# Two wide attentions: V in column halves of TensorE under a streaming P^T, row totals from a ones matrix

## The edit

The attentions of layers 0 and 3 get a function of their own, unrolled over 64 heads. V (64 columns) is now the stationary operand, and P^T streams, up to 512 columns at a time; head 2g writes partitions 0 to 63 of the result, head 2g+1 partitions 64 to 127. A ones matrix of 64 columns, as stationary operand, meets the same P^T tiles, so that each row total stands in all 64 partitions of its head. VectorE inverts that whole tile, 128 x 512, and multiplies. The result comes out with features on partitions, so the turning and its copy go; Wo is applied without the gate, the 8 groups of a batch add up in PSUM, and the gate is applied when a batch is added to x. V has no columns of ones. In layer 3 GpSimd cuts the four tiles of a head in one go after its last exponential.

```diff
@@ -388,28 +388,18 @@
 def values_by_parts(core, name, w, width):
 
     nc = core.nc
-    loaded, vps, va, vd, v_ones, w_high, w_split, h_high, h_split = (signal(core, n) for n in (
-        "loaded", "v_psum", "v_by_act", "v_by_dve", "v_ones", "w1_high", "w1_split", "h_high", "h_split"))
-    v, dv, C = core.v, width // HEADS, 512
+    loaded, vps, va, vd, w_high, w_split, h_high, h_split = (signal(core, n) for n in (
+        "loaded", "v_psum", "v_by_act", "v_by_dve", "w1_high", "w1_split", "h_high", "h_split"))
+    v, C = core.v, 512
     jobs = [(t, c) for t in range(NT) for c in range(width // C)]
     with ExitStack() as ctx:
         tmp = lambda n, dt=F32: ctx.enter_context(nc.sbuf_tensor(f"{n}_{name}", [P, width], dt))
         w_sb, w_hi, w_lo = tmp("wv"), tmp("wv_high", F32R), tmp("wv_low", F32R)
         ps = ctx.enter_context(nc.psum_tensor(f"v_ps_{name}", [P, 4, C], F32))
-        heads = C // dv
-        head_columns = lambda t, h, n: v[:, t, h * (dv + 1):(h + n) * (dv + 1)]\
-            .rearrange("p (h e) -> p h e", e=dv + 1)
-        out_of = lambda t, c: head_columns(t, c * heads, heads)[:, :, 0:dv]
-        bank = lambda n: ps[:, n % 4, :].rearrange("p (h c) -> p h c", c=dv)
+        bank = lambda n: ps[:, n % 4, :]
         columns = lambda c: slice(c * C, (c + 1) * C)
         tokens = lambda b: slice(b * S, (b + 1) * S)
         with nc.Block() as block:
...
-                        act.activation(out_of(t, c), bank(n), ACT.Copy).then_inc(va.sem, 1)
+                        act.copy(v[:, t, columns(c)], bank(n)).then_inc(va.sem, 1)
...
-                        dve.tensor_copy(out_of(t, c), bank(n)).then_inc(vd.sem, 1)
-    stage_ends(core, loaded=16, v_psum=len(jobs), v_by_act=len(jobs) // 2, v_by_dve=len(jobs) // 2, v_ones=2,
...
+def wide_attention(core, layer, causal, wq, wk, wo, bo):
...
+    G, DV, SCALE = 8, 64, 64 ** -0.5
+    NG, NJ = B * G, B * HEADS
+    QR = 5
...
+        q_st, q_b = tmp("q_parts", [P, QR, S], F32R), tmp("q_parts_b", [P, QR, S], F32R)
+        k_a, k_b = tmp("k_parts_a", [P, 4, S], F32R), tmp("k_parts_b", [P, 4, S], F32R)
+        pt = tmp("probs_t", [P, 4, Q, S])
+        rz = tmp("z_inverse", [P, S])
+        nm = tmp("neg_max", [P, 2, Q])
+        tick = tmp("tick", [P, 1])
+        ctx_t = tmp("ctx_t", [P, S])
+        yg = rz[:].rearrange("p (q d) -> p q d", q=Q)
+        s_ps, p_ps = psum("s_ps", [P, 2, S]), psum("p_ps", [P, 2, S])
+        qk_ps, o_ps, z_ps, y_ps = (psum(n, [P, S]) for n in ("qk_ps", "o_ps", "z_ps", "ya_ps"))
+
...
+        STEPS_OF = ((), (0,), (1,), (2, 3))
...
+                def select(j):
+
+                    pool.wait_ge(*probs((j + 1) * Q))
+                    pool.tensor_tensor(tick[:], core.zeros[:, 0:1], core.zeros[:, 0:1], ALU.add)
+                    for i in range(Q):
+                        own = pt[:, j % 4, i, i * P:(i + 1) * P]
+                        last = pool.affine_select(out=own, in_=own, compare_op=ALU.is_ge, fill=0.0, base=0,
+                                                  pattern=[[1, P]], channel_multiplier=-1)
+                    last.then_inc(masked.sem, 1)
+                    pool.wait_ge(*masked(j + 1))
+
...
+                def scores(j, i):
+                    if i == 0:
+                        pe.wait_ge(*q_made(j + 1))
+                        pe.wait_ge(*k_high(j + 1))
+                    if i == 1 and j:
+
+                        pe.wait_ge(*max_placed(j))
+                    if j or i >= 2:
+                        pe.wait_ge(*neg_max(j * Q + i - 1))
+                    mm = pe.matmul(s_ps[:, i % 2, 0:keys(i)], q_st[:, j % QR, i * P:(i + 1) * P], k_a[:, j % 4, 0:keys(i)],
+                                   start=True, stop=True)
+                    if causal:
+                        mm = pe.matmul(s_ps[:, i % 2, i * P:(i + 1) * P], core.ident_bf[:], core.mask[:], start=False,
+                                       stop=True, skip_group_check=True)
+                    mm.then_inc(s_full.sem, 1)
+
+                def turn_max(j):
+
+                    pe.wait_ge(*neg_max((j + 1) * Q))
+                    pe.matmul(turned, nm[:, j % 2, :], core.ident[:], start=True, stop=True).then_inc(max_turned.sem, 1)
+
+                def scores_t(j, i):
+                    if j or i >= 2:
+                        pe.wait_ge(*probs(j * Q + i - 1))
+                    into = p_ps[:, i % 2, seen(i)]
+                    pe.matmul(into, k_a[:, j % 4, i * P:(i + 1) * P], q_st[:, j % QR, seen(i)], start=True, stop=False)
+                    if i == 0:
+                        pe.wait_ge(*k_made(j + 1))
+                        pe.wait_ge(*max_placed(j + 1))
+                    pe.matmul(into, k_b[:, j % 4, i * P:(i + 1) * P], q_b[:, j % QR, seen(i)], start=False, stop=True)\
+                      .then_inc(probs_full.sem, 1)
+
+                def times_v(g, c):
+
+                    if c == 0:
+                        pe.wait_ge(*ctx_made(g))
+                    pe.wait_ge(*(masked(2 * g + 2) if causal else probs((2 * g + 1) * Q + c + 1)))
+                    for h in range(2):
+                        j = 2 * g + h
+                        f = (in_batch(g) * 2 + h) * DV
+                        mm = pe.matmul(o_ps[half(h), seen(c)], core.v[:, batch(g) * Q + c, f:f + DV], pt[:, j % 4, c, seen(c)],
+                                       start=c == 0, stop=c == Q - 1, skip_group_check=True)
+                    if c == Q - 1:
+                        mm.then_inc(o_full.sem, 1)
+                    if c == 0:
+                        pe.wait_ge(*z_inverse(g))
+                    for h in range(2):
+                        mm = pe.matmul(z_ps[half(h), seen(c)], core.ones[:, 0:DV], pt[:, (2 * g + h) % 4, c, seen(c)],
+                                       start=c == 0, stop=c == Q - 1, skip_group_check=True)
+                    if c == Q - 1:
+                        mm.then_inc(z_full.sem, 1)
+
+                def project_out(g):
+                    pe.wait_ge(*ctx_made(g + 1))
+                    if in_batch(g) == 0:
+                        pe.wait_ge(*y_gated(batch(g)))
+                    for q in range(Q):
+                        mm = pe.matmul(y_ps[:, q * P:(q + 1) * P], ctx_t[:, q * P:(q + 1) * P], wo_sb[:, in_batch(g), :],
+                                       start=in_batch(g) == 0 and q == 0, stop=in_batch(g) == G - 1,
+                                       skip_group_check=True)
+                    mm.then_inc(y_full.sem, 1)
+
+                def window(j):
+
+                    g = (j - 3) // 2
+                    has_v = j >= 3 and g < NG
+                    chunk = 0 if j % 2 else 2
+                    if j < NJ:
+                        scores(j, 0)
+                    if 1 <= j <= NJ:
+                        turn_max(j - 1)
+                    if has_v:
+                        times_v(g, chunk)
+                    for i in range(1, Q):
+                        if i == 3 and j < NJ:
+                            pass
+                        for k in STEPS_OF[i]:
+                            if k == 3 and j < NJ:
+                                scores(j, 3)
+                            if 1 <= j <= NJ:
+                                scores_t(j - 1, k)
+                        if i < 3 and j < NJ:
+                            scores(j, i)
+                        if i == 2 and has_v:
+                            times_v(g, chunk + 1)
+                    if j % 2:
+                        if j >= 5:
+                            project_out((j - 5) // 2)
+                        if (j + 3) // 2 < NG:
+                            project((j + 3) // 2, 0, k_made(j + 3))
+                    else:
+                        if j // 2 + 1 < NG:
+                            project(j // 2 + 1, 1, q_made(j + 4))
+
...
+                def exps(j, i):
+                    act.wait_ge(*probs_full(j * Q + i + 1))
+                    if i == 0 and j >= 4:
+                        act.wait_ge(*z_full((j - 4) // 2 + 1))
+                    act.activation(pt[:, j % 4, i, seen(i)], p_ps[:, i % 2, seen(i)], ACT.Exp).then_inc(probs.sem, 1)
+
...
+                def place_max(j):
+
+                    dve.wait_ge(*max_turned(j + 1))
+                    tiles = lambda a: a.rearrange("p (t c) -> p t c", t=Q)
+                    dve.tensor_tensor(tiles(q_b[max_rows(j), j % QR, :]), turned.unsqueeze(1).broadcast_to([Q, Q, P]),
+                                      tiles(core.own_tile[0:Q, :]), ALU.mult).then_inc(max_placed.sem, 1)
+
+                def invert(g):
+                    dve.wait_ge(*z_full(g + 1))
+                    if g and in_batch(g) == 0:
+                        dve.wait_ge(*x_added(batch(g)))
+                    dve.reciprocal(rz[:], z_ps[:]).then_inc(z_inverse.sem, 1)
+
+                def normalise(g):
+                    dve.wait_ge(*o_full(g + 1))
+                    dve.wait_ge(*z_inverse(g + 1))
+                    if g:
```

(215 more changed lines are left out.)

## The computation

```python
b, s, _ = x.shape                                    # 4, 512
q = (x @ Wq).reshape(b, s, H, DH)                    # H, DH = 16, 64
k = (x @ Wk).reshape(b, s, H, DH)
v = (x @ Wv).reshape(b, s, H, DH)
scores = jnp.einsum('bqhd,bkhd->bhqk', q, k) * SCALE
attn = jax.nn.softmax(scores, axis=-1)
out = jnp.einsum('bhqk,bkhd->bqhd', attn, v).reshape(b, s, H * DH)
return out @ Wo + bo
```

## Where the time went without the edit

| | |
|---|---|
| time, median of 3 runs | 2645.41 us (2642.78 to 2648.21) |
| span of the profiled execution | 2641.0 us, TensorE at a mean granted clock of 0.906 |
| TensorE (PE), matmuls | 2212.1 us busy, 84% |
| its weight loads (PEld) | 1799.8 us, 68% |
| VectorE (DVE), ScalarE (ACT), GpSimd (POOL) | 1782.9, 1272.8, 688.4 us |
| product with V, L734 | 4608 matmul instructions, 645.1 us busy, idle before them 2.1 us |
| turning of the result, L745, layers 0 and 3 | 256 instructions, 38.5 us busy |
| row maxima, L923 | 768 instructions, 424.0 us busy |

### Its profile

How to read it: one execution, slowest core, us unless ns; L and a number is a source line. 1 busy time by engine, 2 the same in 40 slices (tenths; PEclk the granted TensorE clock), 3 DMA queues, 4 the chain that set the end, 5 groups by cost and what they waited for, 6 DMA issues and landing times. The chain is left out here.

```text
span 2641.0 us, 43928 instructions
## 1 busy us (share of the span) xinstructions
PE 2212.1 (84%) x12924; PEld 1799.8 (68%) x12924; DVE 1782.9 (68%) x3742; ACT 1272.8 (48%) x2392; POOL 688.4 (26%) x1601
## 2 busy tenths in 40 slices
PE   6699999996899599999689998469859999997052
PEld 5588888885677388888557776248648888886051
DVE  3466666664999477777579996559936777774233
ACT  3455555553788344444345554335535666663030
POOL 0411111101321433333221210024343333330415
PEclk8899999997999699999789998679979999997586
DMA  3000000000220000000021100024200000000072
GB/s 112 24 8 8 8 8 8 8 2 10 97 71 16 8 4 4 4 4 2 11 83 50 45 24 1 6 78 151 92 25 13 10 10 10 10 4 1 31 207 65
DMA packets 81230, 88.17 MB, mean 33 GB/s; under 512 B 16028, under 2 KB 64727, under 8 KB 80983
## 3 DMA queue, kind: packets, MB, share of 16 engines
q1 hardware_dynamic: 77816, 78.79, 9.5%
q0 software_dynamic: 3328, 8.33, 1.0%
HBM read 75.34 MB, written 11.80 MB: 33 GB/s over the span
## 5 line engine op out<-in xcount | busy, mean ns | idle before, releaser
L734 PE MATMUL o_ps<-v,probs_t 128*128 (+1 forms) x4608 | 645.1, 277 | 2.1 <-POOL probs_t L646 1.8
L848 ACT ACTIVATE probs_t<-p_ps 128x512 f32<-128x512 f32 (+3 forms) x768 | 362.1, 489 | 582.3 <-PE p_ps L716 350.8
L734 PEld LDWEIGHTS o_ps<-v,probs_t 128*128 128x128 f32 x4608 | 599.1, 192 | 50.9 <-issue 28.4
L923 DVE TENSOR_REDUCE neg_max<-s_ps 128x1 f32<-128x512 f32 (+3 forms) x768 | 424.0, 553 | 165.6 <-PE s_ps L695 112.6
L692 PE MATMUL s_ps<-k_parts_a,q_parts 128*128 128x512 f32 (+3 forms) x768 | 319.4, 417 | 41.8 <-ACT k_parts_a L842 17.1
L706 PE MATMUL p_ps<-q_parts,k_parts_a 128*128 128x512 f32 (+3 forms) x768 | 301.5, 396 | 0.1
L1475 DVE TENSOR_TENSOR a_low_e<-weighed_e,a_high_e 128x512 fp32r<-128x512 f32 (+1 forms) x324 | 268.9, 830 | 0.3
L644 POOL TENSOR_TENSOR tick<-zeros 128x1 f32<-128x1 f32 x512 | 113.6, 222 | 489.9 <-ACT probs_t L848 486.3
L79 PE MATMUL up_ps<-h_high_e,w_high_e 128*128 128x512 f32 (+1 forms) x520 | 210.2, 404 | 19.7 <-DVE h_low_e L1499 19.1
L1416 ACT CAST a_high_e<-weighed_e 128x512 fp32r<-128x512 f32 (+1 forms) x324 | 199.4, 615 | 51.2 <-DVE weighed_e L1470 49.1
L934 DVE TENSOR_TENSOR q_parts_b<-o_ps,own_tile 4x512 fp32r<-4x512 f32 x128 | 87.1, 680 | 196.8 <-PE o_ps L723 196.8
(11 more groups left out here) (287 smaller groups left out, 4253.2 us busy)
## 6 DMA issues: line engine op xcount, KB each, us to landing
g_slot_e<-g_rows SPq DMA_DIRECT2D x66, 512.0 KB, 3.9
wq_slot<-l_wq SPq DMA_DIRECT2D x80, 64.0 KB, 1.8
slots_in<-zeros SPq DMA_DIRECT2D x8, 512.0 KB, 7.4
wk_slot<-l_wk SPq DMA_DIRECT2D x64, 64.0 KB, 1.9
w_slot_e<-l_w SPq DMA_DIRECT2D x16, 256.0 KB, 2.9
se_xb<-slots_in SPq DMA_DIRECT2D x16, 256.0 KB, 3.3
se_w<-l_w SPq DMA_DIRECT2D x16, 256.0 KB, 3.4
slots_out<-se_y POOLq DMA_DIRECT2D x16, 256.0 KB, 3.4
```

What stands on the lines that cost most here:

```text
L734: mm = pe.matmul(o_ps[:, h % 2, i, 0:PV_COLS], pt[:, h % 2, c, i * P:(i + 1) * P], core.v[:, batch(g) * Q + c, bass.ds((in_batch(g) * hpg ...
L848: act.activation(pt[:, h % 2, i, seen_by(i)], p_ps[:, i % 2, seen_by(i)], ACT.Exp)\
L923: dve.tensor_reduce(nm[:, h % 2, q:q + 1], s_ps[:, i % 2, 0:keys(q)], AX_X, ALU.max, negate=True)\
```

## A guess before measuring

TensorE was taken to bound both wide attentions; +35 us for the streamed product and +227 us of TensorE idling behind the reciprocal, together about +260 us, gave 2905 us, between 2780 and 3120.

## Timing with the edit

New time over old: 1.177, so slower.

The changed kernel takes 3110.81 us (median; 3108.45 to 3114.17) against 2644.1 us for the kernel before: a ratio of 1.177, 95% interval 1.175 to 1.179, 467 us slower. The profiled execution spans 3110.9 us at a mean granted clock of 0.847, where it was 0.906.

The account below looks back on a forecast made before the run.

Parts of the forecast that it names:

- the reciprocal from two small ones: VectorE, once a pair: 6.8 ns an element from two short reciprocals, so an estimated 3.6 us for 512 elements.
- gaps of 3.3 and 3.8 us a pair: TensorE idle before the product with V in layers 0 and 3, 32 pairs each, waiting for VectorE: +227 us.
- 35 us dearer: Streamed product with V and totals on TensorE: about 93 us added, turning (38.5) and breaks (about 20) saved, +35 us left.
- The one in which the halves don't overlap: Product with V: column halves don't overlap in f32, 330 us on top of the gap's cost, near 3200 us; no separate chance.
- The opposite one: Reciprocal near a plain pass, 0.7 us, and halves overlapping without loose ends: 2600 us; faster by over 0.2% had 0.07.

## Looking back

### Why the direction was right and the size too small

**The main cause.** The changed kernel is 467 us slower (3111 against 2644) because a 3.36 us reciprocal on VectorE, once for each pair of heads, stands in front of a product that TensorE can't start before it. With a plain copy in its place, 0.69 us (the division is then left out), the kernel took 2810 us: 301 us of the 467 hang on that one instruction. They are not all waiting. With the reciprocal and its wait kept, and the wait only filled with useless matmuls, the kernel took 2964 us, 147 us less: TensorE's granted clock, which in the changed kernel falls from 1.00 to 0.50 inside the gap, stayed at 1.00. A pass of 512 columns in f32r took 0.63 us behind the gap and 0.40 elsewhere, and a key tile of the product (V and ones for both heads, eight passes) 3.61 us instead of 1.86.

**The wait.** The prediction extrapolated the reciprocal from two small ones, 171 ns for 4 elements and 252 for 16, to 3.6 us for 512, and it took 3.36. The Trainium skill, in "VectorE: DVE Perf Modes" (First, the fixed hardware budget), says that VectorE divides by iteration, with a repeat count of 8, and gives no duration. The trace agrees that it is no plain pass: 3.36 us against 0.69 for a multiply of the same size, 4.9 times as long. The prediction gave TensorE gaps of 3.3 and 3.8 us a pair, the time by which VectorE's chain outlasts the work that TensorE has left; they measured 2.65 to 2.67 in layer 0 and 2.77 in layer 3, 171 us in all instead of 227. Here the order on VectorE had been read incompletely. The low part of q (what is left of q when its rounded part is taken off) stands in the chain too, another 0.69 us, and TensorE meets the chain twice: 1.05 us (1.28 in layer 3) before a projection that shares a PSUM bank with that low part, and then the gap before the product. Both gaps together are 3.7 and 4.05 us a pair, close to what had been put into one.

**The missing term.** The sum had no price for the clock. The profile before shows 1.00 through both attentions, with TensorE busy 100 of 100 us, and 0.74 in stretches where it was busy 63 or 64 of 100, so the sign was there. What a gap costs is its length plus the slow passes behind it: here 2.7 us of gap brought 1.75 us for the key tile behind it and some 0.9 us for the six passes after that, 2.6 us in all. This term, 147 us by the kernel with the filled gap, is most of the 206 us between the 2905 us forecast and the 3111 measured. No other term stood for it, and 3111 is only 9 us inside the range's upper end of 3120: that the range held is in good part luck.

**The second, small wait.** The projections of q and k now share one PSUM bank, where there had been two, so each waits until VectorE has made the low parts: in the changed kernel 95 us before the one and 30 us before the other, the starts of the layers included. The prediction hadn't seen this wait. With the low part put before the last row maxima on VectorE, in the kernel with the copy, the time fell from 2810 to 2738 us, 72 us, although 34 us of waiting moved in front of the product with V. Of the 94 us that are then left over the kernel before, the two waits that remain (before the projection and before the product with V) make an estimated 57 us: 0.46 us a pair in layer 0 and 1.31 in layer 3. The product itself makes some 13 us, as told next. The other 24 us were not taken apart.

**The product itself.** The prediction had it 35 us dearer, with the two column halves overlapping but a pass apart. A slip is in that sum: its row of 0.92 us for eight passes makes 7.4 us for 64 and 4.6 for 40, not 6.8 and 4.3, and with these the term is about 7 us. The halves overlap almost fully: eight passes of 512 columns take 1.87 us in two halves and 3.57 when both heads are put in one half, which made the kernel 345 us slower. Less its waits, a pair of heads takes 16.8 us in layer 0 and 13.4 in layer 3 (in the kernel with the copy and the low part put first), against 16.4 and 13.3 before: some 13 us for 32 pairs of layer 0, next to nothing in layer 3. So the product with V gained nothing: four key tiles of 1.87 us, 7.5 us a pair in layer 0, half of them for the totals, against 7.4 us for the old passes of 96 columns under four stationary tiles.

**The rivals.** The one in which the halves don't overlap, put at 3200 us, would have added about what putting both heads in one half added, and is refuted by that run. The opposite one, a reciprocal at the pace of a plain pass, is refuted by its 3.36 us; but even with a copy of 0.69 us the kernel was 6% slower than before, and with the low part put first as well still 3.5%, so the 2600 us of that rival were wrong too: it saw neither the wait before the projections nor that the new product saves nothing.

**The split depends on the order of removal.** The kernel with the copy still has slow passes at 10 of the 32 pairs of layer 3, some 16 us. So a part of its last 72 us is clock as well, not only waiting, and the 147 us of the filled gap are not simply a part of the 301.

### What to carry to other kernels

An operation that is new in shape is to be priced per element, and its place in the chain counts more than its engine's busy share: VectorE was less busy after the change than before, and yet set the time. A wait on a full TensorE may have to be counted twice, once for itself and once for the passes at half clock behind it: here 2.7 us of gap and 2.6 us behind it. A profile with a granted clock of 1.00 has this to lose. When a buffer is saved by sharing a PSUM bank, look at who reads it last: here VectorE's low part held the next projection back by 1.05 us a pair.

### What the runs showed of the hardware

- Passes in different column halves run at the same time in f32. In the changed kernel, at full clock, two with V start at 409.0, two more at 409.4, and two with ones at 409.9. The Trainium skill, "TensorEngine Tiling (Array Packing)" (Key Properties), says that different tiles can load weights and multiply in parallel; the 1.87 us against 3.57 us above agree with it.
- Each half seems to keep its own order. With the order V, ones, V, ones in the program the second head's V still started together with the first head's V, at 403.7 us, and the kernel took 2823 us, not the 3110 estimated for turns in program order. The Trainium skill, "TensorE: Matmul & The Clock Gate" (The mechanism), has matmuls start strictly in program order; the starts in this trace differ from that. The time speaks for the array, and not for the order in which the records are written; nothing else was tried.
- Ten matmuls with no use, put into each wait, made a kernel 147 us faster (2964 against 3111 us). In the changed kernel, where idle stretches of 1.05 and 2.67 us had 1.5 us of work between them, the passes were slow behind each of 28 gaps in a row of layer 0 (134 to 779 us), with the granted clock at 0.50 where it was read (397 to 402 us). With the copy the 1.28 us wait of layer 3 had slow passes behind it at 10 of 32 pairs and none at the others, and the 1.05 us wait of layer 0 never had; what decides that is not shown.
- A reciprocal costs 6.3 ns an element ((3358 - 252) ns over 496 elements), a plain multiply of 128 x 512 from PSUM 0.69 us in all.
